# Four graph layers in one kernel: a reordered diffusion, the last products in column halves, the attention input built inside the heads' block, and table loads moved into two norms

## The chip, the cores and the metric

The kernel runs on one Trainium2 chip, on 8 cores. Each core handles one batch element of `x` (1024 nodes of 64 features, float32) and loads the whole adjacency matrix and all weights for itself; the cores don't talk to each other. The metric is the device time of the slowest core in microseconds (us). The engines are called as the profile calls them: PE is TensorE (matrix products), DVE is VectorE, ACT is ScalarE, POOL is GpSimd, SP issues the transfers.

## The reference

Four layers follow each other. Each adds its result to its input and normalises every node over its 64 features.

```python
x = layernorm(x + L0(x, adj, embedding, weight, bias))
x = layernorm(x + L1(x, net_params, adj))
x = layernorm(x + L2(x, adj, Wh, bh, W_out, b_out))
x = layernorm(x + L3(x, H, adj, W, W_ind, a_node, a_gn, a_ge, fcW, fcb, av))

# L0: node-specific weights over three diffusion orders
As = [I, A, 2*A@A - I]
out = sum_k einsum('bni,nio->bno', As[k] @ x, embedding . weight[:, k]) + embedding @ bias
# L1: two times z = relu((A @ z) @ W_l)
# L2: 8 heads h = x@Wh; s = (h @ h.T) * adj, zeros -> -1e16; softmax(s) @ h + b;
#     leaky_relu; then one more such layer on the 1024 joined features
# L3: hypergraph attention over 64 edges: for each edge e
#     all_he = elu(beta_e*h + (1-beta_e)*agg_e); g = sum_e coef[n,e] * all_he[e,n]
#     and a learned mixture of g with adj/deg @ (x @ W_ind)
```

## The kernel before

The state `xn` lies in SBUF as 8 chunks of 128 nodes by 64 features. PSUM is divided once for all layers: two tiles `wide0`, `wide1` of 1024 columns, a tile `pair` of 1024, and `spare`, whose halves are `bank_u` and `bank_m`. The program is a row of blocks. In a block every engine has its own list of instructions, in the order in which it is written, with explicit semaphores between the engines; at the end of a block all engines meet, and only then does the next begin. Nothing is scheduled by a planner: what stands first on an engine runs first.

**Layer 0** (`node_weight_convolution`, L51). PE turns `xn`, then multiplies it with the transposed adjacency chunk by chunk as the chunks arrive (`diffuse`, L41, 16 products of 512 columns in pairs that share the array). The product, turned back, is `cheb1`. The second diffusion (L146) takes `cheb1`. `times_weights(j, orders)` (L110) makes, for one pair j of the 4 node pairs, the products of three orders with the raw weights, each 1024 columns wide for both members of the pair. Before, PE waits at L139 for the weights and the embedding, does order 0 of pair 0, then the second diffusion, then orders 1 and 2, then pairs 1 to 3. DVE multiplies each result of 1024 columns by the embedding (L186) and adds up over 16 (L188), eight times, and adds the result to `x` (L191).

**Norms** (`layer_norm`, L309). DVE and ACT alternate on `xn`; ACT loads the table for the square root first (L330), and two of the norms also let PE and ACT do some side work (`products`, `read_products`). After the norms behind layers 1 and 2 a block of its own (`retire_semaphores`, L1210) lets POOL clear the used semaphores.

**Layer 2** (`turn_input` L708, `attention_pass` L375). `turn_input` is a block of its own: ACT loads the table for the exponential, PE turns `xn` (L730), ACT copies it to `xt_halves` (L718), PE doubles it with `fold_twice` (L734), ACT and DVE copy the halves of `xt` (L720, L725). Then the heads' block: PE makes the keys of head 0 (L501), ACT copies them (L585), PE makes scores (L426), and from then on every step has a multiplication by the adjacency on DVE (L613), a fill and a shift with the row maximum (L620, L625), an exponential on ACT (L546), eight transposes on PE (L438), their copies on ACT (L557) and the weighted sum on PE (L451). There are 64 steps for the heads and 8 for the output layer.

**Layer 3** (`hypergraph_attention`, L759). After its preparation it loops over 32 edge pairs e. DVE gates (L1114), ACT does a relu and an exponential (L1011, L1013), POOL adds the two (L1059, called u in the code), DVE multiplies the sum with the spread coefficients (L1168, called p), and PE adds up over the edges (L911).

## Time and profile before

| | us |
|---|---|
| median of 3 runs | 529.85 (529.81 to 530.16) |
| the profiled execution, its own time | 528.38 |
| its span on the slowest core (core 0) | 526.6 |
| spans of the 8 cores | 523.2 to 526.6 |
| PE busy / DVE busy / ACT busy / POOL busy | 439.0 / 379.8 / 282.3 / 92.7 |

The parts of the span on core 0, from the starts of their first instructions: layer 0 from 0 to 64.4, norm 0 to 69.5, layer 1 to 91.2, norm 1 to 97.1 (with the block that clears semaphores), layer 2 to 387.1, norm 2 to 393.0, layer 3 to 518.5, norm 3 and the store to 526.6.

```profile
PE   4589587478999999999999999967839789999981
DVE  0007966289987979888888989149464799999954
PEclk9879979599999999999999999998977899999985
DMA  7979100140000000000000000000005000000000
```

Each digit is the busy share of 1/40 of the span (13.2 us) in tenths; PEclk is the clock granted to TensorE in tenths of full speed (10 would be 2.4 GHz, 5 is 1.2 GHz), DMA the mean busy share of the core's 16 DMA engines. The long plateaus are the attention heads and the edge loop. The dips lie at the seams between the layers.

### The profile page before, as it was taken

The numbers are of one execution on the slowest core, as the hardware profiler recorded it, in microseconds if no ns is written. First come the engines' busy times: TensorE is split into PE (matmuls) and PEld (weight loads), VectorE is DVE, ScalarE is ACT, GpSimd is POOL, SyncE is SP. The second block draws the span as 40 slices with busy tenths as digits, with TensorE's granted clock in tenths as the row PEclk, the third lists the DMA queues.
The fourth block names the chain that finished last, engine by engine and source line by source line (L and its number), as shares of the span: only waits on it lengthen the run. The fifth ranks groups of instructions, "written<-read, shape, count | busy, mean of one in ns | idle before, by whom it ended". The sixth has DMA issues, their size and how long they took to land. (4 is left out here: it accounts for less than half of the span.)

```text
span 526.6 us, 6616 instructions; the slowest of 8 cores (523.2 to 526.6 us)
## 1 busy us (share of the span) xinstructions
PE 439.0 (83%) x2478; PEld 213.9 (41%) x2478; DVE 379.8 (72%) x510; ACT 282.3 (54%) x431; POOL 92.7 (18%) x53
## 2 busy tenths in 40 slices
PE   4589587478999999999999999967839789999981
PEld 1224233134545545454545555624623432343321
DVE  0007966289987979888888989149464799999954
ACT  1000011347776767767676777517632396989921
POOL 1000000000000000000000000000012367889940
PEclk9879979599999999999999999998977899999985
DMA  7979100140000000000000000000005000000000
GB/s 218 252 135 303 63 7 0 37 123 1 1 1 1 1 1 0 2 2 0 1 1 0 1 2 0 1 1 0 1 12 150 0 1 0 1 1 1 0 1 20
DMA packets 13615, 17.70 MB, mean 34 GB/s; under 512 B 8960, under 2 KB 10240, under 8 KB 13456
## 3 DMA queue, kind: packets, MB, share of 16 engines
q1 hardware_dynamic: 13584, 17.28, 12.1%
q8 instruction: 20, 0.33, 0.3%
q14 instruction: 11, 0.09, 0.1%
HBM read 17.02 MB, written 0.26 MB: 33 GB/s over the span
## 5 line engine op out<-in xcount | busy, mean ns | idle before, releaser
L613 DVE TENSOR_TENSOR l_scaled_scores<-wide,adj_rows 128x1024 f32<-128x1024 f32 x72 | 88.0, 1222 | 20.5 <-PE wide L426 19.9
L546 ACT ACTIVATE l_probs<-l_probs,l_neg_max 128x1024 f32<-128x1024 f32 x72 | 82.8, 1150 | 33.4 <-DVE l_neg_max L625 33.4
L557 ACT ACTIVATE l_probs_t<-pair 128x512 f32<-128x512 f32 x144 | 77.8, 592 | 31.6 <-PE pair L438 31.4
L438 PE MATMUL pair<-ident,l_probs 128*128 128x128 f32 x576 | 78.9, 280 | 15.8 <-ACT l_probs_t L557 7.2
L625 DVE CUSTOM_DVE_ANT_0 l_probs<-l_scaled_scores,l_probs 128x1024 f32<-128x1024 f32 x72 | 87.7, 1218 | 0.1
L438 PEld LDWEIGHTS pair<-ident,l_probs 128*128 128x128 f32 x576 | 62.1, 141 | 55.6 <-ACT l_probs L546 30.4
L426 PE MATMUL wide<-l_keys,l_xt 64*128 64x512 f32 x256 | 73.2, 652 | 0.7 <-ACT l_keys L585 0.7
L451 PE MATMUL spare<-l_probs_t,xn 128*64 128x256 f32 x480 | 65.0, 392 | 0.0
L620 DVE TENSOR_SCALAR l_probs<-l_scaled_scores 128x1024 f32<-128x1024 f32 x72 | 53.1, 738 | 7.7 <-PE pair L438 7.6
L451 PEld LDWEIGHTS spare<-l_probs_t,xn 128*64 128x64 f32 x480 | 29.1, 136 | 47.6 <-issue 33.7
L1114 DVE SCALAR_TENSOR_TENSOR adj_rows<-l_hT,l_agg_e,wide 128x1024 f32<-128x1024 f32 x32 | 40.8, 1278 | 2.4 <-PE wide L902 1.7
L1011 ACT ACTIVATE adj_rows<-adj_rows,l_nagg_e 128x1024 f32<-128x1024 f32 x32 | 36.7, 1146 | 8.2 <-DVE adj_rows L1114 7.8
L705 POOL TENSOR_TENSOR l_h2t<-l_h2t,l_mix_part 128x512 f32<-128x512 f32 x6 | 7.6, 1270 | 165.5 <-ACT l_mix_part L581 165.5
L330 ACT ACT_TABLE_LOAD x4 | 5.1, 1283 | 53.3 <-PEq L83 40.1
L1059 POOL TENSOR_TENSOR adj_rows<-adj_rows,l_leaky 128x1024 f32<-128x1024 f32 x11 | 26.8, 2432 | 9.2 <-ACT l_leaky L1013 8.0
L1059 POOL TENSOR_TENSOR adj_rows<-adj_rows,l_masked 128x1024 f32<-128x1024 f32 x11 | 26.2, 2386 | 6.7 <-ACT l_masked L1013 5.2
L426 PEld LDWEIGHTS wide<-l_keys,l_xt 64*128 64x128 f32 x256 | 19.9, 189 | 17.7 <-issue 14.9
L902 PE MATMUL wide<-l_beta_s,l_pick 128*128 128x512 f32 x64 | 23.5, 455 | 3.2 <-DVE adj_rows L1114 2.7
L902 PE MATMUL wide<-l_c_s,l_pick 128*128 128x512 f32 x64 | 23.2, 443 | 2.9 <-DVE l_beta_tanh L1168 1.3
L1059 POOL TENSOR_TENSOR adj_rows<-adj_rows,l_alphaT 128x1024 f32<-128x1024 f32 x10 | 23.9, 2390 | 4.1 <-DVE l_beta_tanh L1168 1.4
L902 PEld LDWEIGHTS wide<-l_beta_s,l_pick 128*128 128x128 f32 x64 | 10.2, 196 | 27.3 <-DVE adj_rows L1114 22.1
L1168 DVE TENSOR_TENSOR l_weighted<-adj_rows,wide 128x1024 f32<-128x1024 f32 x16 | 19.5, 1217 | 2.4 <-POOL adj_rows L1059 1.1
(261 smaller groups left out, 534.1 us busy)
## 6 DMA issues: line engine op xcount, KB each, us to landing
adjT<-in_adjT SPq DMA_DIRECT2D x8, 512.0 KB, 10.0
adj_rows<-in_adj SPq DMA_DIRECT2D x8, 512.0 KB, 9.7
adjT_early<-in_adjT SPq DMA_DIRECT2D x1, 2048.0 KB, 9.8
l_adjT_late<-in_adjT SPq DMA_DIRECT2D x1, 2048.0 KB, 9.8
l_w_raw<-in_weight SPq DMA_DIRECT2D x2, 768.0 KB, 18.4
l_whT<-in_WhT SPq DMA_DIRECT2D x2, 256.0 KB, 20.0
l_wh<-in_Wh SPq DMA_DIRECT2D x2, 256.0 KB, 4.7
l_maskT<-in_HT SPq DMA_DIRECT2D x2, 256.0 KB, 3.9
```

The source lines that it names most:

```text
L426: last = nc.tensor.matmul(half_of(k.wide[q % 2], h), a.xt[tile_of(h), c % 2, (c // 2) * P:(c // 2 + 1) * P], keys(i)[tile_of(h), :], start ...
L438: last = nc.tensor.transpose(k.pair[:, mc * P:(mc + 1) * P], a.probs[q % 3][:, mc * P:(mc + 1) * P], k.ident[:, :])
L451: last = nc.tensor.matmul(ctx_bank(n)[tile_of(t), g * 2 * P:(g + 1) * 2 * P], values(block), a.probs_t[g][:, block, t * 2 * P:(t + 1) * 2 ...
L546: nc.scalar.activation(a.probs[q % 3][:, :], a.probs[q % 3][:, :], ACT.Exp, bias=a.neg_max[:, col:col + 1], scale=-1.0, accum_out=a.sums[: ...
L557: nc.scalar.activation(a.probs_t[n % 2][:, h * G:(h + 1) * G, turned_columns(c)], turned_block[:, h * G:(h + 1) * G, :], ACT.Copy).then_in ...
L613: nc.vector.tensor_tensor(by_parity(a.scaled_scores[q % 2][:, :]), by_parity(k.wide[q % 2][:, :]), adj_by_parity(q % NC), ALU.mult).then_i ...
L620: nc.vector.tensor_scalar(a.probs[q % 3][:, :], a.scaled_scores[q % 2][:, :], 0.0, MASKED, ALU.is_equal, ALU.mult).then_inc(filled, 1)
L625: nc.vector.tensor_tensor_reduce(out=a.probs[q % 3][:, :], in0=a.scaled_scores[q % 2][:, :], in1=a.probs[q % 3][:, :], scale=-1.0, scalar= ...
L902: last = nc.tensor.matmul(half(rows_of[kind, e], h), both, half(src, h), start=True, stop=True)
L1011: nc.scalar.activation(r_t[e % 3], w_t[e % 3], ACT.Relu, bias=nagg_e[:, e:e + 1], scale=-1.0).then_inc(r_done, 1)
L1059: nc.gpsimd.tensor_tensor(u_t[e % 2], r_t[e % 3], e_t[e % 3], ALU.add).then_inc(u_done, 1)
L1114: nc.vector.scalar_tensor_tensor(out=w_t[e % 3], in0=hT[:, :], scalar=agg_e[:, e:e + 1], in1=rows_of["beta", e][:, :], op0=ALU.subtract, o ...
```

## The change

Five edits. (1) In layer 0 the second diffusion stands before the wait for the weights, and order 0 of pair 0 follows it. (2) The products of the last pair are made column half by column half, each half with its own signal, and DVE takes them in halves of 512 columns. (3) `turn_input` is gone. The heads' block turns `xn` itself, ACT and DVE copy half of it each to `xt_halves`, and the doubled input comes straight from `xn` by products with the identity (`double_input`), half of them before and half behind the keys of head 0. (4) The blocks that clear semaphores are gone: POOL clears them within norms 1 and 2, and in these ACT loads the table for the exponential right behind the square root. (5) In layer 3 the last of POOL's 32 additions is done by DVE, ahead of the last but one multiplication.

```diff
                     for i in orders:
-                        for col in range(CH):
+                        for col in parts:
...
+                pe.wait_ge(cheb1_act, 1)
+                pe.wait_ge(cheb1_dve, 1)
+                diffuse(nc, k, cheb1, prod[1], range(NC)).then_inc(prod_ready, 1)
                 pe.wait_ge(w_loaded, 16 * 3)
...
-                times_weights(0, (0,))
-                pe.wait_ge(cheb1_act, 1)
-                pe.wait_ge(cheb1_dve, 1)
-                diffuse(nc, k, cheb1, prod[1], range(NC)).then_inc(prod_ready, 1)
-                times_weights(0, (1,))
+                times_weights(0, (0, 1))
...
-                for j in range(1, G):
+                for j in range(1, G - 1):
...
+                pe.wait_ge(y_read, 2 * (G - 2))
+                for col in range(CH):
+                    times_weights(G - 1, range(K), (col,)).then_inc(y_ready, 1)
...
+                for n in range(2 * CH):
+                    col, t = divmod(n, 2)
+                    c, own = NC - 2 + t, slice(col * O // CH, (col + 1) * O // CH)
...
+                    nc.vector.tensor_tensor(weighted[t][:, own, :], y[(G - 1) % 2][t][:, col * 512:(col + 1) * 512].rearrange("p (o d) -> p o d", d=D), emb_b, ALU.mult).then_inc(y_read, 1)
+                    dve.wait_ge(y_read, NC - 1 + n)
+                    nc.vector.reduce_sum(summed[:, c, own], weighted[t][:, own, :], axis=AX_X).then_inc(summed_ready, 1)
...
                 nc.scalar.activation(std[:, :], var[:, :], ACT.Sqrt).then_inc(std_ready, 1)
+                if then_exp:
+                    nc.scalar.preload_act_table(ACT.Exp)
                 if products is not None:
...
+            if retired:
+                @block.gpsimd
+                def _(pool):
+                    nc.clear_and_free_semaphores(retired)
...
+            def double_input(t):
+
+                for c in range(t, NC, 2):
+                    for half in range(2):
+                        last = nc.tensor.matmul(k.wide[1][tile_of(half), t * H2 + c // 2 * P:t * H2 + (c // 2 + 1) * P], k.xn[:, c, 0, :], k.ident[:, :], start=True, stop=True)
+                last.then_inc(input_doubled, 1)
+
             if not out:
+                for j in range(G):
+                    last = nc.tensor.transpose(k.wide[0][:, j // 2 * H2 + j % 2 * P:j // 2 * H2 + (j % 2 + 1) * P], k.xn[:, 2 * j:2 * j + 2, 0, :].rearrange("p c f -> p (c f)"), k.ident[:, :])
+                last.then_inc(input_turned, 1)
+                double_input(0)
+                pe.wait_ge(halves_act, 1)
+                pe.wait_ge(halves_dve, 1)
                 nc.tensor.matmul(k.bank_m, a.gram[:, 0, :], a.xt_halves[:, :], start=True, stop=True).then_inc(first_keys, 1)
+                double_input(1)
+                pe.wait_ge(xt_act, 1)
             for q in range(4):
+                if q == 1 and not out:
+                    pe.wait_ge(xt_dve, 1)
...
-        turn_input(nc, k, a)
...
-                for e in range(EP):
+                for e in range(EP - 1):
                     pool.wait_ge(e_done, e + 1)
...
+                    if e == EP - 2:
+                        dve.wait_ge(e_done, EP)
+                        dve.wait_ge(p_done, EP - 2)
+                        nc.vector.tensor_tensor(u_t[(EP - 1) % 2], r_t[(EP - 1) % 3], e_t[(EP - 1) % 3], ALU.add).then_inc(last_u_done, 1)
...
-        layer_norm(nc, k, "_2", spread_degrees, copy_degrees)
-        retire_semaphores()
+        layer_norm(nc, k, "_2", spread_degrees, copy_degrees, retired=retired_semaphores(), then_exp=True)
```

On PE in layer 0 (`cheb0T`, `cheb1T`, `cheb2T` are the turned orders, `l_cheb` is `cheb1`), the difference of the order is:

```order
 L46 MATMUL spare<-adjT,xn 64x512 x10
 L137 MATMUL pair<-ident,l_cheb1T 128x128 x4
+L46 MATMUL spare<-adjT,l_cheb 64x512 x16
 L116 MATMUL wide<-l_w_raw,l_cheb0T 128x512 x4
-L46 MATMUL spare<-adjT,l_cheb 64x512 x16
 L116 MATMUL wide<-l_w_raw,l_cheb1T 128x512 x4
 L116 MATMUL wide<-l_w_raw,l_cheb2T 128x512 x4
```

The 16 products of the second diffusion moved ahead of the first four that need the weights; nothing was added.

On PE at the entry of layer 2, before (L730 and L734 are `turn_input`, L501 the keys, L426 the scores, the branches are ends and beginnings of blocks):

```order
L215 UNCONDITIONAL_BRANCH
L727 UNCONDITIONAL_BRANCH
L730 MATMUL wide<-ident,xn 128x128 x4
L734 MATMUL wide<-l_xt_halves,l_fold_twice 128x512 x2
L713 UNCONDITIONAL_BRANCH
L413 UNCONDITIONAL_BRANCH
L501 MATMUL spare<-l_xt_halves,l_gram 128x512
L426 MATMUL wide<-l_keys,l_xt 128x512 x4
```

and now (L530 turns, L525 is `double_input`, L535 the keys, L447 the scores):

```order
L227 UNCONDITIONAL_BRANCH
L434 UNCONDITIONAL_BRANCH
L530 MATMUL wide<-ident,xn 128x128 x4
L525 MATMUL wide<-ident,xn 64x128 x8
L535 MATMUL spare<-l_xt_halves,l_gram 128x512
L525 MATMUL wide<-ident,xn 64x128 x8
L447 MATMUL wide<-l_keys,l_xt 128x512 x4
```

One block boundary went, the two products with `fold_twice` went, and 16 small ones came, which need `xn` and no copy.

On ACT around the end of norm 2, before (L306 copies the spread degrees, L987 the turned input of layer 3):

```order
L334 ACTIVATE ln_std<-ln_var 128x8
L306 ACTIVATE rdeg_halves<-pair 128x512
L322 UNCONDITIONAL_BRANCH
L983 UNCONDITIONAL_BRANCH
L985 ACT_TABLE_LOAD
L987 ACTIVATE l_xt<-wide 128x256
```

and now:

```order
L346 ACTIVATE ln_std<-ln_var 128x8
L348 ACT_TABLE_LOAD
L318 ACTIVATE rdeg_halves<-pair 128x512
L334 UNCONDITIONAL_BRANCH
L999 UNCONDITIONAL_BRANCH
L1002 ACTIVATE l_xt<-wide 128x256
```

The table load moved from the beginning of layer 3 into the norm, ahead of the copy of the degrees.

## Rows read from the trace of the kernel before

**Rows 1.** Busy time of the engines in the heads' steady stretch, core 0.
```profile
core 0: us, PE busy (x) PEld busy (x) DVE busy (x) ACT busy (x) POOL busy (x), PEclk, DMA share, GB/s
136.00:351.00 215.00, 204.11 (x1396) 110.06 (x1396) 170.62 (x236) 146.48 (x255) 8.23 (x7) 1.00 0.00 1
```
**Rows 2.** Timeline, layer 0: start us, us, engine, line, what, [idle before <-releaser].
```profile
23.86 0.43 DVE L175 COPY l_cheb<-pair 128x256 f32<-128x256 f32 x1 [8.35 <-PE pair L137]
28.21 3.79 PE L116 MATMUL wide<-l_w_raw,l_cheb0T 64*128 64x512 f32 x8 [4.39 <-DMA l_emb<-in_emb]
```
**Rows 3.** Busy time by stretch in layer 0, columns as in rows 1.
```profile
28.21:31.93 3.72, 3.72 (x9) 1.19 (x9) 0.00 (x0) 0.00 (x0) 0.00 (x0) 0.50 0.93 207
31.93:39.40 7.47, 7.47 (x36) 2.35 (x34) 0.00 (x0) 0.00 (x0) 0.00 (x0) 0.95 0.53 101
```
**Rows 4.** Timeline of core 3, the same place as rows 2.
```profile
25.62 0.42 DVE L175 COPY l_cheb<-pair 128x256 f32<-128x256 f32 x1 [8.52 <-PE pair L137]
28.76 2.08 PE L116 MATMUL wide<-l_w_raw,l_cheb0T 64*128 64x512 f32 x4 [3.18 <-DMA l_emb<-in_emb]
```
**Rows 5.** Span and mean granted clock of core 3.
```profile
core 3: 525.4 us, clock 0.933
```
**Rows 6.** Timeline, the last pair of layer 0 on DVE.
```profile
58.51 1.23 DVE L186 TENSOR_TENSOR l_weighted<-pair,l_emb 128x1024 f32<-128x1024 f32 x1 [0.28 <-PE spare L116]
```
**Rows 7.** Timeline, from norm 1 to the first scores, and a price from layer 3.
```profile
95.35 0.69 DVE L358 TENSOR_TENSOR xn<-xn,ln_rstd 128x512 f32<-128x512 f32 x1
97.17 1.09 PE L730 MATMUL wide<-ident,xn 128*128 128x128 f32 x4 [7.05 <-PEq L1212]
...
101.20 0.69 DVE L725 COPY l_xt<-wide 128x512 f32<-128x512 f32 x1 [5.16 <-PE wide L734]
102.21 2.04 PE L501 MATMUL spare<-l_xt_halves,l_gram 128*128 128x512 f32 x2 [1.06 <-PEq L713]
...
104.94 3.38 PE L426 MATMUL wide<-l_keys,l_xt 64*128 64x512 f32 x8 [0.69 <-ACT l_keys L585]
107.07 1.23 DVE L613 TENSOR_TENSOR l_scaled_scores<-wide,adj_rows 128x1024 f32<-128x1024 f32 x1 [5.17 <-PE wide L426]
...
405.06 1.09 PE L871 MATMUL wide<-l_alphaT,xn 128*64 128x128 f32 x16 [0.65 <-DVE l_alphaT L1081]
```
**Rows 8.** Busy time by stretch at the entry of layer 2, columns as in rows 1.
```profile
99.00:101.20 2.20, 2.08 (x4) 0.50 (x4) 0.00 (x0) 0.02 (x1) 0.00 (x0) 0.50 0.00 0
...
107.00:108.00 1.00, 1.00 (x6) 0.15 (x2) 0.93 (x1) 0.00 (x0) 0.00 (x0) 0.61 0.99 246
```
**Rows 9.** Timeline, the end of norm 2 and the beginning of layer 3.
```profile
390.32 0.58 ACT L306 ACTIVATE rdeg_halves<-pair 128x512 f32<-128x512 f32 x1
...
391.28 0.69 DVE L358 TENSOR_TENSOR xn<-xn,ln_rstd 128x512 f32<-128x512 f32 x1
...
392.99 1.28 ACT L985 ACT_TABLE_LOAD   x1 [2.09 <-PEq L1212]
...
393.34 4.37 POOL L1046 CAST l_pick<-fold 128x1024 fp32r<-128x1024 f32 x4 [55.61 <-POOLq L1212]
393.39 1.27 DVE L1065 TENSOR_SCALAR l_mask<-l_h_rows 128x512 f32<-128x512 f32 x1
...
394.58 0.41 DVE L1067 COPY l_xt<-wide 128x256 f32<-128x256 f32 x1
```
**Rows 10.** Timeline, the end of the edge loop, and POOL behind one DVE addition.
```profile
463.57 2.83 POOL L1059 TENSOR_TENSOR adj_rows<-adj_rows,l_leaky 128x1024 f32<-128x1024 f32 x1
...
502.14 2.37 POOL L1059 TENSOR_TENSOR adj_rows<-adj_rows,l_leaky 128x1024 f32<-128x1024 f32 x1
...
...
506.87 1.22 DVE L1168 TENSOR_TENSOR l_weighted<-adj_rows,wide 128x1024 f32<-128x1024 f32 x1 [1.10 <-POOL adj_rows L1059]
```
**Rows 11.** DVE instructions of tile `l_coef`: durations in ns, first and last start.
```profile
L1124 DVE TENSOR_TENSOR l_coef<-l_lg,l_fill x1: 691/691/691, 412.7 to 412.7; 128x512 f32<-128x512 f32 x1
...
L1155 DVE TENSOR_TENSOR l_coef<-xn,l_ind_rows x1: 1277/1277/1277, 462.9 to 462.9; 128x512 f32<-128x512 f32 x1
```

More of the change, by code:

```diff
@@ L177, in _ @@
                 nc.vector.scalar_tensor_tensor(out=turned_orders[2][:, :], in0=prod[1], scalar=2.0, in1=turned_orders[0][:, :], op0=ALU.mult, op1=ALU.subtract).then_inc(cheb2T_ready, 1)
-                for c in range(NC):
+                for c in range(NC - 2):
                     j, t = divmod(c, 2)
@@ L1208, in sem, with retired_semaphores @@
             return in_use[-1]
-        def retire_semaphores():
-            with nc.Block() as block:
-                @block.gpsimd
-                def _(pool):
-                    nc.clear_and_free_semaphores(in_use)
+        def retired_semaphores():
+            before = list(in_use)
             in_use.clear()
+            return before
         k.sem = sem
```

59 lines of the change are left out of this document (25 added, 34 removed).

## The prediction

> **What bounds the kernel now.** I read the page's busy shares by slice first: PE is at nine tenths almost everywhere, with dips where layers meet. In the steady stretch of the heads PE is busy for 204.1 of 215 us at full clock [rows 1]; nothing in the change touches it, so a microsecond won ahead of the heads arrives at the end only if the whole rhythm shifts with it. The chain of waits at the very end is norm 3 alone and says nothing about the seams. So I went through the timeline at the five places that the diff touches, and asked at each which wait ends last. The sums are made against the profiled execution: span 526.6, its own time 528.38, so 1.8 lies around the span. The runs' median is 529.85, 1.5 above that execution; I take the gains off the median.
>
> **Edit 1, the second diffusion ahead of the weights.** `cheb1` is complete at 23.86 + 0.43 = 24.29, but PE begins again at 28.21, released by the landing of the embedding [rows 2]. For 3.9 us it has nothing to do, while the second diffusion has all it needs: the adjacency is in SBUF, since the first diffusion used it. The change fills the gap with that diffusion. The work up to the first finished pair is the same set of products; only the order differs, and the diffusion (7.5 us in the row of 31.93 to 39.40) covers the rest of the wait for the weights. Both orders begin at the low clock: the first 3.7 us were granted 0.50, 1.2 GHz, and the next stretch 0.95, so PE worked about 4.5 us before it had 2.4 GHz [rows 3]. The change starts colder work earlier, not more of it. If the clock returned a microsecond or two later in relation to the start, half of that would be lost. Gain on core 0: 28.21 - 24.29 = 3.9. The metric is the slowest core, however. On core 3 the same gap is 28.76 - 26.04 = 2.7 [rows 4], its span 525.4 [rows 5]. Core 0 would come down to 526.6 - 3.9 = 522.7, core 3 to 525.4 - 2.7 = 522.7. With eight cores near each other one will draw worse than its neighbours; I take 3.5, bounds 2.4 and 4.2.
> The transfers issued in this stretch are not moved. The later consumers of loads come 3.5 us sooner; in the page's slices the DMA engines are down to a tenth in the fifth (53 to 66 us) and still in the two behind it, and layer 1, the first reader of what came last, begins at 69.5; 3.5 us sooner it still has its data.
>
> **Edit 2, the last pair in halves.** PE finishes pair 3 when DVE has just finished pair 2: DVE waits only 0.28 us before its first multiplication of 1.23 [rows 6]. That is all a half signal can save. The price is eight DVE instructions in place of four. A 512-column addition costs 691 ns [rows 11], a 1024-column one of this kind 1.23, so 8 x 0.69 - 4 x 1.23 = 0.6 more. DVE's instructions overlap a little at their ends, and that overlap comes twice as often. I take a loss of 0.2, bounds a loss of 0.5 and a gain of 0.28. DVE is what ends the layer here, so this counts in full.
>
> **Edits 3 and 4 at norm 1 and the entry of layer 2.** Before, norm 1's last instruction ends at 95.35 + 0.69 = 96.04 and DVE gets its first scores at 107.07 [rows 7]: 11.0 us, all at 1.2 GHz, since the clock is 0.50 at 99 to 101 and rises only within 107 to 108 [rows 8]. This is a chain: boundary, clearing of semaphores, boundary, transposes, copy, doubling, copies, boundary, keys, copy, scores.
> Now: one boundary, which costs 102.21 - (101.20 + 0.69) = 0.32 from the copy's end to PE's start. Four transposes 1.1. The first eight small products of `double_input`: the nearest row is eight 128x128 products on column tiles at full clock, 1.09 [rows 7]; at half clock at most 2.2. I take 1.8, since part of a record is its tail. The copies to `xt_halves` lie beside them. Keys 2.04. Second eight, 1.8 again, beside which ACT copies the keys (an ACT copy of this size ends well within 1.8). First scores until DVE starts: 107.07 - 104.94 = 2.13. Sum at the low clock: 0.3 + 1.1 + 1.8 + 2.0 + 1.8 + 2.1 = 9.1, a gain of 1.9 even if the clock never rises.
> But PE now works with hardly a gap, where it had several before, 1.06 and 0.69 us among them. At layer 0 the clock rose after 4.5 us of unbroken work [rows 3]. The same here leaves 9.1 - 0.3 - 4.5 = 4.3 us of the chain at 2.4 GHz, worth half, 2.1. Together 4.0. With a rise two microseconds later it is 3.0. Between these I take 3.6, bounds 1.9 and 4.6. Behind the first scores DVE is the pace for the first steps, and everything follows in step. The clearing on POOL lies beside a norm in which POOL does nothing, and the table load of 1.28 follows the square root, beside the DVE work that ends the norm: both hidden. If that cover failed, the load would cost at most the 1.28 that it costs now.
>
> **Edit 4 at norm 2.** Here the block that clears semaphores goes as well: norm 2's DVE work ends at 391.28 + 0.69 = 391.97, and layer 3 begins at 392.99 [rows 9], so 1.02, of which 0.32 stays. But ACT gets a load of 1.28 ahead of its copy of the degrees, which began at 390.32. It would now end at 390.32 + 1.28 + 0.58 = 392.2, 0.2 to 0.3 behind DVE, and the block waits for it. Layer 3 begins near 392.6: gain 0.35. The load that disappears from layer 3 hides there already: ACT is done with it at 394.27, while DVE's copy of the other half of the turned input starts at 394.58, behind the mask instruction of 1.27, and PE needs both. Bounds: 0.1, and 0.8 if the mask gets by sooner (below).
>
> **Edit 5, the last addition on DVE.** POOL takes 2.37 for an addition. Its last one ends just before the last multiplication at 506.87, for which DVE waited 1.10 [rows 10]. On its face the move saves about 1.1, this wait: a DVE instruction takes 1.22 where POOL takes 2.37, and nothing but the last addition keeps the last multiplication. The trace speaks against it. L1155 is a DVE addition of two SBUF operands, 512 columns, in the middle of the edge loop, and takes 1277 ns; L1124, alike in kind and size but with POOL idle, takes 691 [rows 11]. And the POOL addition behind it takes 2.83 instead of 2.37 [rows 10]. So each waited for the other. The new addition stands ahead of the last but one multiplication, which itself needs POOL's addition of 502.14 to 504.51; so DVE comes to it while POOL works. If it must wait for that, it runs from 504.5 to 505.7, the two multiplications follow from 505.65 and 506.85, and the last starts where it started before. Gain 0, bounds -0.3 and 1.1; I take 0 since L1155 is the row nearest to it.
> The Trainium skill bears on this twice. "GPSIMD Engine Reference", Engine selection, sends an elementwise addition to VectorE since GpSimd is about 2x slower with two inputs; the rows agree on the durations (2.37 against 1.22), and by that rule alone the sum would be 1.1 larger. "SBUF — State Buffer", Who interferes with whom, says that a VectorE instruction with two SBUF inputs contends with a GpSimd instruction that reads SBUF and that whoever issues first keeps the shared pair for the whole instruction; by it the gain is nil, and L1155's 1277 against 691 agrees.
>
> **Sum.** 3.5 - 0.2 + 3.6 + 0.35 + 0 = 7.25. 529.85 - 7.25 = 522.6. The profiled execution would be near 521.1, its span near 519.3.
>
> **The rivals.**
> *The clock stays low at the entry of layer 2.* For it: PE was busy there for 2.08 of 2.20 us and still at 0.50 [rows 8], and small products may not count like large ones. Against it: the gaps go. Only 1.9 of the 3.6 is won, less 0.1: 524.4.
> *The tail and the mask pay as well.* DVE's addition isn't held, or is held for less, and in layer 3 the mask passes ahead of POOL's first cast. The two start 50 ns apart (393.34 and 393.39) [rows 9], and the mask takes 1.27 for 512 columns where it has to wait; a small shift turns their order, and then PE's transposes (1.1 from the block's start) release the copy, 0.45 sooner. 522.6 - 1.1 - 0.45 = 521.05, so 521.1. Against it: L1155.
> *No gain arrives.* What is won ahead is waited for again, at a load or at the entry of a block. The page's transfers are quiet from the fifth slice to layer 2, which excludes nearly all of it. 529.85.
> *Slower: the heads' rhythm.* PE's idle time in the steady stretch is 215 - 204.1 = 10.9 us over 56 steps, 0.2 a step [rows 1]. The first scores now come soon after each other, at another clock, and another offset between PE, ACT and DVE can settle in which PE's handoffs are exposed twice as long. That costs 10.9 - 7.25 = 3.65 net: 533.5. It decides from an idle time of 18.2 us, 0.32 a step. Against it: PE's order of instructions from the first scores on is the same, and DVE, the pace of the first steps, sets the offset anew.
>
> **How the numbers follow.** Forecast 0.56 (its own range 521.2 to 524.1), low clock 0.16, tail and mask 0.17, no gain 0.04, slower 0.04; 0.03 is for what I don't see. About 0.2% is what a measurement of this kernel can tell from no change, 1.06 us. Faster: 0.92; within: 0.04; slower: 0.04. The range takes in the first three cases with the spread of term one over the cores and a late or early clock: 520.0 to 525.4.
>
> **What would show it.** In the trace of the changed kernel: the diffusion starts within 0.1 us of `cheb1`'s copies, and the first DVE multiplication of layer 0 comes 3.9 us sooner on core 0. The stretch from it to the end of layer 0 is 0.2 longer. From norm 1's last instruction to the first scores on DVE 7.0 to 8.0 us, with the clock at 1.00 before the second scores. Norm 2 ends with the copy of the degrees, not with DVE. DVE's addition shows about 2.4 us, or its start at 504.5 in today's times. The prediction is wrong if PE shows a new wait for a load in layer 0, if the idle time of PE in the heads' stretch differs from 10.9 by more than 2, or if the entry of layer 2 takes more than 9.2.

## The result, and the profile after

The changed kernel takes 522.54 us (median of 4 runs, 522.03 to 523.40) against 530.0 for the kernel before in the same comparison: ratio 0.9861, 95% interval 0.9844 to 0.9878. The forecast was 522.6. The profiled execution took 522.36, its span is 520.3. Here and below, medians and ratios leave out the runs in which one die took over 1% longer than the other at a lower clock, and those over 1.5% above the fastest run of the same kernel.

The number is right; the way to it is not the one that I had forecast. The view of spans and granted clocks by core, columns core, span, mean granted TensorE clock, says so first:

```profile
core 2: 511.4 us, clock 0.957
...
core 4: 520.3 us, clock 0.942
```

Before, all eight lay between 523.2 and 526.6, with a median of 525.3. Now they lie between 511.4 and 514.4, but for core 4; the median is 513.25, 12 us less. The slowest gained 6.3, the typical one nearly twice that. (Over the cores of all four runs the median is 514.2.) The page's slices, which answer to those shown of before (core 4 here):

```profile
PE   5699586769999999999999998866839679999981
PEclk9889878799999999999999999989968899989996
```

The seams are still there, in slices 5 to 9 and 25 to 33, only shorter. I cut the program at the same instructions in both traces, on each core; each entry is the least and the most over the eight cores:

| stretch | before | after | gain forecast |
|---|---|---|---|
| end of `cheb1` to first DVE multiplication | 16.93 to 19.80 | 12.63 on seven cores, 14.76 on core 4 | 3.5 |
| from there to the end of layer 0 | 21.04 | 21.16 | -0.2 |
| norm 0's end to norm 1's end (layer 1) | 24.80 to 26.91 | 24.80 to 26.81 | 0 |
| norm 1's end to first scores on DVE | 11.03 | 6.81 to 7.53 | 3.6 |
| first to 64th scores (heads) | 218.96 to 219.15 | 218.95 to 218.97 | 0 |
| 64th to 72nd scores (output pass) | 44.25 | 44.26, 45.67 on cores 0, 4, 6 | 0 |
| norm 2's end on DVE to `masked` | 5.28 | 4.53 | 0.35 |
| `masked` to last gating | 102.2 to 103.6 | 102.3 to 102.6, 104.1 to 104.2 on cores 0, 4, 6 | 0 |
| last gating to last product p | 7.28 | 7.07 | 0 |
| `g` to the start of norm 3 | 7.19 to 9.27 | 7.18 | 0 |

**Layer 0.** Timeline of core 2 (start, length, engine, line, what, [idle before <- releaser]), with a row of busy times behind it (stretch, length, busy time of PE, PEld, DVE, ACT and POOL with instruction counts, granted clock, DMA share, GB/s):

```profile
22.20 0.42 DVE L177 COPY l_cheb<-pair 128x256 f32<-128x256 f32 x1 [6.17 <-PE pair L137]
22.77 7.09 PE L46 MATMUL spare<-adjT,l_cheb 128*64 128x512 f32 x32 [0.61 <-DVE l_cheb L177]
35.26 1.23 DVE L188 TENSOR_TENSOR l_weighted<-wide,l_emb 128x1024 f32<-128x1024 f32 x1 [4.67 <-PE wide L116]
...
21.20:29.79 8.59, 7.67 (x36) 3.06 (x37) 0.42 (x1) 0.64 (x2) 0.00 (x0) 1.00 0.94 178
```

The diffusion starts 0.15 us behind the copy, where PE waited 3.9 us for the embedding [rows 2], and the granted clock is 1.00, 2.4 GHz, all through. Before, the same stretch began with 3.7 us at 0.50 [rows 3]: PE had stood still. Core 4, the slowest, in the same views:

```profile
22.06 1.08 PE L46 MATMUL spare<-adjT,xn 128*64 128x512 f32 x4 [2.63 <-DMA adjT<-in_adjT]
24.99 0.42 DVE L177 COPY l_cheb<-pair 128x256 f32<-128x256 f32 x1 [9.26 <-PE pair L137]
25.56 9.22 PE L46 MATMUL spare<-adjT,l_cheb 128*64 128x512 f32 x32 [0.61 <-DVE l_cheb L177]
40.17 1.23 DVE L188 TENSOR_TENSOR l_weighted<-wide,l_emb 128x1024 f32<-128x1024 f32 x1 [4.67 <-PE wide L116]
...
23.60:28.10 4.50, 3.66 (x10) 1.57 (x12) 0.42 (x1) 0.57 (x2) 0.00 (x0) 0.50 0.90 145
```

The last chunk of the adjacency landed late, PE stood still for 2.63 us, and behind that it worked at 0.50, 1.2 GHz: 9.22 us for 16 products (32 records) that take 7.09 elsewhere. So core 4 ends this stretch 4.9 us behind core 2 (40.17 against 35.26), 2.8 by the load and 2.1 by the clock.

**Entry of layer 2**, timeline of core 4, to be read beside [rows 7]:

```profile
92.56 0.69 DVE L377 TENSOR_TENSOR xn<-xn,ln_rstd 128x512 f32<-128x512 f32 x1
93.58 1.09 PE L530 MATMUL wide<-ident,xn 128*128 128x128 f32 x4 [6.25 <-PEq L334]
94.59 1.98 PE L525 MATMUL wide<-ident,xn 128*64 128x128 f32 x16
96.50 1.93 PE L535 MATMUL spare<-l_xt_halves,l_gram 128*128 128x512 f32 x2
98.36 1.09 PE L525 MATMUL wide<-ident,xn 128*64 128x128 f32 x16
99.38 1.99 PE L447 MATMUL wide<-l_keys,l_xt 64*128 64x512 f32 x8
100.56 1.22 DVE L655 TENSOR_TENSOR l_scaled_scores<-wide,adj_rows 128x1024 f32<-128x1024 f32 x1 [0.37 <-PE wide L447]
```

From 93.25 to 100.56 are 7.31 us. By starts the steps are 0.33, 1.01, 1.91, 1.86, 1.02 and 1.18; forecast at the low clock were 0.3, 1.1, 1.8, 2.0, 1.8 and 2.1. The same sixteen small records take 1.98 us the first time and 1.09 the second: the clock came back in between, at 98.15, 4.6 us after PE's start.

**Norm 2 and layer 3**, timeline of core 4, beside [rows 9]:

```profile
385.32 1.28 ACT L348 ACT_TABLE_LOAD   x1
386.18 0.69 DVE L377 TENSOR_TENSOR xn<-xn,ln_rstd 128x512 f32<-128x512 f32 x1
386.62 0.60 ACT L318 ACTIVATE rdeg_halves<-pair 128x512 f32<-128x512 f32 x1
387.49 4.37 POOL L1061 CAST l_pick<-fold 128x1024 fp32r<-128x1024 f32 x4 [56.27 <-POOLq L334]
...
387.88 0.93 DVE L1080 TENSOR_SCALAR l_mask<-l_h_rows 128x512 f32<-128x512 f32 x1
```

ACT's copy ends at 387.22, 0.35 behind DVE, and holds the boundary, as forecast. But the mask takes 0.93 in place of 1.27: POOL's cast now starts 0.39 ahead of it, where before the two started within 0.05.

**The last addition**, timeline of core 4, beside [rows 10]:

```profile
498.20 2.38 POOL L1074 TENSOR_TENSOR adj_rows<-adj_rows,l_leaky 128x1024 f32<-128x1024 f32 x1
499.52 2.14 DVE L1182 TENSOR_TENSOR adj_rows<-adj_rows,l_masked 128x1024 f32<-128x1024 f32 x1
...
501.58 1.21 DVE L1190 TENSOR_TENSOR l_beta_tanh<-adj_rows,wide 128x1024 f32<-128x1024 f32 x1
```

DVE's addition ends at 501.66, 1.08 behind the end of POOL's (500.58). The DVE multiplication of this size behind it takes 1.21; I take the rest for waiting. **The heads** kept their rhythm, busy times of core 4, in the stretch that answers to [rows 1]:

```profile
129.50:344.50 215.00, 204.47 (x1390) 109.88 (x1388) 170.55 (x236) 146.49 (x255) 8.23 (x7) 0.99 0.00 1
```

PE's idle time is 10.5 us, before 10.9. That stretch isn't all heads, though, as I had taken it: the 64th scores start at 326.0 in the trace of before. Its first 190 us, which are heads alone, have 184.77 us of PE both times, 5.2 us idle; the rest is the entrance of the output layer.

### The profile page after: what moved, and what is told of

It is laid out like the page before. It is cut to its first block and busy times, and to the rows that moved or that the text cites. A ratio compares the mean times of both kernels' runs of the same rounds, so it can differ in the third digit from the quotient of the medians.

```text
span 520.3 us, 6649 instructions; the slowest of 8 cores (511.4 to 520.3 us)
## 1 busy us (share of the span) xinstructions
PE 438.2 (84%) x2506; PEld 214.2 (41%) x2506; DVE 382.6 (74%) x516; ACT 282.3 (54%) x431; POOL 90.4 (17%) x52
## 5 line engine op out<-in xcount | busy, mean ns | idle before, releaser
L447 PE MATMUL wide<-l_keys,l_xt 64*128 64x512 f32 x256 | 72.0, 640 | 0.2 <-DVE l_scaled_scores L655 0.2
L447 PEld LDWEIGHTS wide<-l_keys,l_xt 64*128 64x128 f32 x256 | 19.3, 184 | 15.6 <-issue 13.2
L1074 POOL TENSOR_TENSOR adj_rows<-adj_rows,l_masked 128x1024 f32<-128x1024 f32 x10 | 23.9, 2388 | 7.2 <-ACT l_masked L1028 5.7
L918 PEld LDWEIGHTS wide<-l_beta_s,l_pick 128*128 128x128 f32 x64 | 10.0, 194 | 28.3 <-DVE adj_rows L1129 22.2
```

The costliest lines, as they stand in the source:

```text
L447: last = nc.tensor.matmul(half_of(k.wide[q % 2], h), a.xt[tile_of(h), c % 2, (c // 2) * P:(c // 2 + 1) * P], keys(i)[tile_of(h), :], start ...
L918: last = nc.tensor.matmul(half(rows_of[kind, e], h), both, half(src, h), start=True, stop=True)
L1074: nc.gpsimd.tensor_tensor(u_t[e % 2], r_t[e % 3], e_t[e % 3], ALU.add).then_inc(u_done, 1)
```

## The experiments

My theory after the comparison: the stages did what the diff says, but closing the gap in layer 0 gives more than the gap, because PE doesn't stand still and keeps its clock; the slowest core then pays elsewhere, by a draw of when the adjacency lands and where the clock falls. The main rivals: the gain of layer 0 is itself only a draw; core 4 has a reason of its own; the low clock at the seams is what the slowest core pays, and can be bought off with extra work on PE. The core median below is that over the spans of all cores in the runs of a kernel that count; the kernel before had 526.2, 525.6 and 526.2 beside the three groups of experiments that ran together, with times of 531.25, 529.5 and 531.4.

### Edit 1 alone

```diff
-                times_weights(0, (0,))
-                pe.wait_ge(cheb1_act, 1)
-                pe.wait_ge(cheb1_dve, 1)
-                diffuse(nc, k, cheb1, prod[1], range(NC)).then_inc(prod_ready, 1)
-                times_weights(0, (1,))
+                times_weights(0, (0, 1))
```

with the two waits and the diffusion put ahead of the wait for the weights.

> The kernel before with edit 1 alone: the second diffusion ahead of the weights' products. Theory 'gap and clock' (the edit closes the gap in front of the weights and, since PE no longer stands still there, keeps TensorE at 2.4 GHz on most cores): from the end of `cheb1`'s copies to the first multiplication of layer 0 on DVE 12.6 us on the cores whose granted clock stays at 1.00, 14 to 15 on those that draw 1.2 GHz, in place of 16.9 to 19.8; the median core gains 4 to 6 us, and the slowest 3.5 to 6: time 524 to 526.5. Rival 'gap only', as forecast: 2.4 to 4.2 on every core, time near 526.4, and the 12.6 us seen with the whole change need the other edits too. Rival 'the start of the run': the gain in layer 0 is only a different draw of when the loads land; then the table by core shows 16 to 19 us on some cores again.

Measured: 525.7 us against 531.25, ratio 0.9901 (0.9871 to 0.9932), core median 520.3. From `cheb1` to the first multiplication 12.63 on five cores, 13.81, 13.83 and 14.50 on the others; the rest of layer 0 at 21.04, the entry of layer 2 at 11.03 and the last products at 7.28, all as before. The diffusion takes 7.09 us on core 3 and 8.96 on core 1:

```profile
27.23 8.96 PE L46 MATMUL spare<-adjT,l_cheb 128*64 128x512 f32 x32 [0.61 <-DVE l_cheb L174]
```

"Gap and clock" holds: edit 1 alone gives 12.63, which the gap alone (3.9 on core 0, 2.7 on core 3 [rows 2, 4]) can't. The rest can be added up. Busy times of core 3 before, in the gap and behind it:

```profile
26.04:28.45 2.41, 0.00 (x0) 0.00 (x0) 0.00 (x1) 0.00 (x0) 0.00 (x0) 1.00 0.35 68
28.76:31.88 3.12, 3.12 (x8) 1.18 (x8) 0.00 (x0) 0.00 (x0) 0.00 (x0) 0.50 0.59 140
```

The clock was 1.00 when the gap began and 0.50 behind it; 3.12 us at half the clock lost 1.56. With the gap of 2.72 that is 4.28, and 16.93 - 12.63 = 4.30. On core 0 3.72 us at 0.50 and 7.47 at 0.95 [rows 3] lost 1.86 and 0.37; with the gap of 3.92 that is 6.15, and 18.77 - 12.63 = 6.14. But on core 0 the clock had fallen at 22.5 already, behind waits for chunks of the adjacency, and the gap only kept it low. It was so on five of the eight cores before (0, 1, 4, 6, 7). Such an early fall still comes with edit 1: here on cores 1, 2 and 7, the three above 12.63. How many cores have it is a draw.

In time the edit gives 5.3 us by the ratio (its interval is 3.6 to 6.9) and 5.9 by the core median, where I had 3.5. In the one profile no core is back at 16 us.

### The last pair whole

```diff
-                for col in range(CH):
-                    times_weights(G - 1, range(K), (col,)).then_inc(y_ready, 1)
```

with pair 3 back in the loop of the others and DVE's eight instructions for it back to four.

> The changed kernel with the last pair of layer 0 handed over whole again, in four DVE instructions in place of eight. Theory as forecast (the halves cost 0.2 us, since DVE waits only 0.28 us at this place): the stretch from layer 0's first DVE multiplication to its end falls from 21.16 to 21.04, nothing else moves, time 522.4, not to be told from 522.5. Rival 'the halves save what they say': that stretch becomes 0.3 to 0.6 longer.

Measured: 21.04 on all eight cores in place of 21.16, and no other stretch moved beyond what differs from core to core; time 522.9, ratio 0.9863 (0.9819 to 0.9907). The halves cost 0.12 us, as the sign of the forecast (-0.2) said.

### The attention input in a block of its own

```diff
+        turn_input(nc, k, a)
         attention_pass(nc, k, a, k.HEADS, "_heads_", prefetch=adjT)
```

with the turning and doubling taken out of the heads' block, and no table load in `turn_input`.

> The changed kernel with the attention input turned in a block of its own again, ahead of the heads; the clearing of semaphores and the table load stay where the change put them. Theory 'one chain at both clocks': norm 1's end to the first scores on DVE takes 10.2 to 11.0 us in place of 6.8 to 7.5, all of it at 1.2 GHz, and the time goes up by 3 to 3.7: 525.5 to 526.2. Rival 'the clearing was the larger part': with it still gone, the stretch stays under 9 us and the time under 524.5. Third: the clock alone, if PE's gaps return but the stretch is granted 1.00, 8.5 us.

Measured: 10.08 or 10.09 on all eight cores, time 525.7 (ratio 0.9912, 0.9870 to 0.9954). Timeline of core 0, entry of layer 2:

```profile
89.12 0.69 DVE L377 TENSOR_TENSOR xn<-xn,ln_rstd 128x512 f32<-128x512 f32 x1
90.13 1.09 PE L757 MATMUL wide<-ident,xn 128*128 128x128 f32 x4 [6.24 <-PEq L334]
91.91 2.08 PE L761 MATMUL wide<-l_xt_halves,l_fold_twice 64*128 64x512 f32 x4 [0.69 <-ACT l_xt_halves L745]
...
95.05 2.04 PE L529 MATMUL spare<-l_xt_halves,l_gram 128*128 128x512 f32 x2 [1.06 <-PEq L741]
97.78 3.54 PE L447 MATMUL wide<-l_keys,l_xt 64*128 64x512 f32 x8 [0.69 <-ACT l_keys L613]
99.90 1.22 DVE L641 TENSOR_TENSOR l_scaled_scores<-wide,adj_rows 128x1024 f32<-128x1024 f32 x1 [5.18 <-PE wide L447]
```

The 0.95 us from 11.03 to 10.08 are the clearing of semaphores, 0.81 (from norm 1's end to PE's start 1.13 before, 0.32 here), and the table load, 0.13: before, PE waited 0.82 us for ACT's first copy, which the load held, here 0.69. The merged chain is worth 2.6 to 3.3 (10.08 to 6.81 to 7.53). The gaps of 0.69, 1.06 and 0.69 us are back, and the scores take 3.54 for eight records where they take 1.99 in the merged chain: the clock has not come back. What I had not expected: on seven of eight cores the output pass now takes 45.66 or more, and on six the stretch to the last gating is 105.1 to 105.2. In this one profile a seam that is 3 us longer goes with another output pass, some 220 us later.

### The table load back in layer 3

```diff
-        layer_norm(nc, k, "_2", spread_degrees, copy_degrees, retired=retired_semaphores(), then_exp=True)
+        layer_norm(nc, k, "_2", spread_degrees, copy_degrees, retired=retired_semaphores())
```

> The changed kernel with the table load for Exp back at the head of layer 3 in place of the end of norm 2; norm 2 still clears its semaphores inside. Theory 'the load inside the norm holds its end by 0.35 us and buys the order of mask and cast': norm 2 ends 0.3 us sooner, layer 3's mask instruction takes 1.27 us again or 0.93 as now, and from norm 2's end on DVE to `masked` 4.5 to 4.9 us; time 522.3 to 522.9, no difference that can be measured. Rival 'the load is on the path in layer 3': ACT's first copy starts 1.28 us later than PE's transposes end, and `masked` comes at 5.3 to 5.8 us: time 523.3 to 523.8.

Measured: from norm 2's end on DVE to `masked` 4.20 on all cores, in place of 4.53. Timeline of core 3:

```profile
383.18 0.69 DVE L377 TENSOR_TENSOR xn<-xn,ln_rstd 128x512 f32<-128x512 f32 x1
384.15 1.28 ACT L1001 ACT_TABLE_LOAD   x1 [1.36 <-PEq L334]
384.16 4.37 POOL L1062 CAST l_pick<-fold 128x1024 fp32r<-128x1024 f32 x4 [54.53 <-POOLq L334]
...
384.55 0.93 DVE L1081 TENSOR_SCALAR l_mask<-l_h_rows 128x512 f32<-128x512 f32 x1
385.40 0.41 DVE L1083 COPY l_xt<-wide 128x256 f32<-128x256 f32 x1
385.45 0.39 ACT L1003 ACTIVATE l_xt<-wide 128x256 f32<-128x256 f32 x1
```

The load hides in layer 3 as well (ACT's copy at 385.45 starts 0.05 behind DVE's), so the place in norm 2 costs 0.33 for nothing. My expectation was right that the load held the norm, and wrong that it bought the order of mask and cast: the mask takes 0.93 here too. The cast starts with the block (384.16), where before it started 0.35 behind ACT's first instruction [rows 9], behind POOL's block of clearing; that this is why the order is safe now is argued, not tried. The edit at norm 2 is thus 1.08 for the block that went, less 0.33 for the load. Two runs count, 520.89 and 522.67, too few for a ratio.

### The last addition back on POOL

```diff
-                    if e == EP - 2:
-                        dve.wait_ge(e_done, EP)
-                        dve.wait_ge(p_done, EP - 2)
-                        nc.vector.tensor_tensor(u_t[(EP - 1) % 2], r_t[(EP - 1) % 3], e_t[(EP - 1) % 3], ALU.add).then_inc(last_u_done, 1)
```

> The changed kernel with all 32 additions of the edge loop on POOL again. Theory 'the two engines wait for each other there' (as forecast, DVE's addition brings next to nothing): from the last but one product's start to the last product's start 7.28 us in place of 7.07, so 0.2 lost, the rest of the kernel unchanged, and the stretch from `g` to the start of norm 3 stays at 7.18, since this edit does not touch the clock. Rival 'the move is worth its 1.1 us': 8.1 us or more in that stretch. Second rival: the 0.2 us move the clock's fall, and the stretch behind `g` takes 8.3 us again.

Measured: 7.28 to 7.30 in place of 7.07, 521.77 in its one run. Timeline of core 3, the last two products:

```profile
494.72 1.22 DVE L1183 TENSOR_TENSOR l_beta_tanh<-adj_rows,wide 128x1024 f32<-128x1024 f32 x1 [1.27 <-POOL adj_rows L1074]
...
497.04 1.22 DVE L1183 TENSOR_TENSOR l_weighted<-adj_rows,wide 128x1024 f32<-128x1024 f32 x1 [1.10 <-POOL adj_rows L1074]
```

The two waits of 1.27 and 1.10 add up to 2.37, and the move to DVE saves 0.22 of them: an addition held until POOL is done replaces them. The stretch behind `g` stays at 7.19: its gain of up to 2.1 us is not this edit's.

### Extra products between the loads

```diff
+                    if c >= 3:
+                        nc.tensor.matmul(k.pair[:, 0:512], k.ident[:, :], k.at[:, c - 1, 0:512], start=True, stop=True)
                     pe.wait_ge(adj_loaded[c], 16)
```

> The changed kernel with one extra product of 128x512 on PE (its result is not used) ahead of each wait for a chunk of the adjacency from the fourth on, in the first diffusion. Theory 'the spread of layer 0 is the clock' (PE stands still for a late chunk, and falls to 1.2 GHz): with the extra products the second diffusion is granted 1.00 on more cores, from `cheb1` to the first DVE multiplication 12.6 on all or nearly all, the slowest core gains up to 2 us: time 521 to 522.5; where the chunks come early, the extra products cost at most 5 x 0.22 = 1.1 us ahead of `cheb1`. Rival 'the spread is the arrival of the load': 14 to 15 us still shows on one or two cores, and the time goes up by 0.5 to 1.

Measured: 12.63 on all eight cores, and 523.7 us, ratio 0.9887 (0.9841 to 0.9934), where the changed kernel has 0.9861. In the other twelve profiles with edit 1 in them it is 12.63 on three to seven of eight cores, so the spread of the second diffusion is the clock; that half of the theory holds. The price was wrong: timeline of PE, core 5,

```profile
16.44 1.08 PE L46 MATMUL spare<-adjT,xn 128*64 128x512 f32 x4
17.45 1.13 PE L127 MATMUL pair<-adjT,ident 128*128 128x512 f32 x2
```

One extra product is two records and 1.06 us, as much as a whole chunk, not 0.22 (which is half a product of the diffusion: 7.09 us for 16 products, 32 records); five of them put `cheb1` 3 to 5 us later on most cores (ACT's copy starts at 24.5 to 27.9; in the changed kernel at 20.9 to 23.2). Bought so, the clock costs about as much as it gives or more: the interval of the ratio takes in the changed kernel's.

### Extra products in the norms, too many

```diff
+                    for _ in range(busy):
+                        nc.tensor.matmul(k.wide[0][:, 0:P], k.ident[:, :], k.ident[:, :], start=True, stop=True)
```

in the norms, and the same behind the last pair of layer 0.

> The changed kernel with extra products of 128x128 on PE whose result is not used: 38 behind the last pair of layer 0, 20 in norm 0, 32 in norm 1, 14 in norm 2, where PE has nothing to do. Theory 'the clock at the seams is most of what is left': TensorE stays at 2.4 GHz over the norms, layer 1 takes 22 to 24 us in place of 24.8 to 26.8, norm 1's end to the first scores 4 to 5 us in place of 7, and the time falls by 3 to 6: 516.5 to 519.5. Rival 'the fall comes all the same': extra products at 1.2 GHz take 0.24 us each, outlast the norms by 2 to 4 us, and the time goes up to 525 to 528. Second rival: the clock is saved here and falls a little later, in the heads or in layer 1's tail, and the time does not move (522 to 523).

Measured: 526.1 us, ratio 0.9919 (0.9892 to 0.9945). Timeline of core 0, the end of layer 0:

```profile
50.54 8.75 PE L158 MATMUL wide<-ident 128*128 128x128 f32 x76
```

A product costs 0.23 us at the full clock (I had 0.24 for the low one), and 38 of them hold the block's end until 59.3, while DVE was done at 56.4. Norm 0 becomes 8.02 (from 5.12). No theory is tested by that, it is a mistake of size; but the clock did stay at 1.00 in norm 0 and from norm 1's end to the first scores on all cores, and four cores paid 47.1 to 47.5 us in the output pass.

### Both small losses removed

The last pair whole, and the table load in layer 3: the two diffs above together.

> The changed kernel with the last pair of layer 0 whole again and norm 2's table load back in layer 3, both at once. Theory 'terms add': layer 0 0.12 shorter, norm 2's end to `masked` 4.20 in place of 4.53; together 0.45 below the changed kernel, 522.1, not to be told from it by the time alone, but seen on every core in the stages. Rival: the two shift the fall of the clock in the output pass or in layer 3, and cores move by 1.4 us either way.

Measured: 518.6 and 519.9 in the two runs that count, ratio 0.9791 (0.9745 to 0.9837). Layer 0 at 21.04, `masked` at 4.20, as the terms say, but the time is 3 us better. I ran it again, beside the changed kernel.

### The changed kernel again

> The changed kernel itself once more, for the spread. Theory 'the slowest core is a draw' (when the adjacency lands, and where TensorE falls to 1.2 GHz): each run has another slowest core, spans of the cores from 511 to 521 with the median core near 513.5 to 515.5, the time 521.5 to 524. Rival 'one core is slow for a reason of its own' (core 4 was the slowest in the first profile): it is core 4 again.

Measured: 521.39 us (520.66 to 528.03, six runs), ratio 0.9838 (0.9795 to 0.9881), core median 516.4. The slowest core was 5, 5, 1, 1, 6 and 4: a draw. In the profile core 5 is the slowest at 518.6, with nothing wrong behind `cheb1`; it spends 31.4 us of its span outside the stretch from `cheb1` to the end of norm 3, where core 4 spends 26.5. Its loads came late. This profile also shows a clock that no earlier one had, core 0, a stretch of layer 0:

```profile
44.00:56.00 12.00, 12.00 (x48) 5.24 (x46) 10.11 (x9) 0.00 (x0) 0.00 (x0) 0.81 0.93 304
```

PE is busy for 12 of 12 us at a granted 0.81, neither of the two levels. Every core that had it took 21.9 to 23.8 for the weights of layer 0 in place of 21.04 to 21.16. All four kernels that ran together on this chip show it, and none of the ten profiles before: it belongs to the chip or the moment, not to an edit. The Trainium skill, "TensorE: Matmul & The Clock Gate", in Seeing it yourself, describes a peak-current limit of 13/16 of the clock for a whole die once three of its cores run dense products; the level agrees with 0.81. Here it held for 6 to 15 us in layer 0 alone, and in one of the four profiles two cores of a die kept 1.00 while the other two had it.

### Both small losses removed, again

> The changed kernel with the last pair whole and the table load in layer 3, again, since its two undisturbed runs gave 518.6 and 519.9. Theory 'terms add': the stages are 0.45 shorter, and the median over more runs is 521 to 522.5, so 0.3 to 1 below the changed kernel in the same call. Rival 'more than the terms': below 520, with a cause that the stages must then show.

Measured: six runs of 518.1, 518.7, 520.8, 526.0, 526.1 and 526.2 us, core median 515.2. The ratio, 0.9775 (0.9737 to 0.9813), takes the lower three, with a median of 518.73. But in each of the upper three it is one core alone that stands out, at 524.0 or 524.1, and the two dies lie within 1% of each other. That is a draw of the same kind as the run of 528.0 of the changed kernel above, which does count there. With all six on both sides the medians are 523.4 here and 521.4 there, so the times don't show that this kernel is faster. The core median, 515.2 against 516.4, is 1.2 us lower, of which the two terms explain 0.12 and 0.33. Part of the rest is seen in the stages. On the cores that pay 45.67 in the output pass, the stretch from `masked` to the last gating takes 104.1 to 104.3 with the load in norm 2 (nine of eleven such cores, over the two profiles of the changed kernel and three that differ from it elsewhere), and 101.7 to 103.1 with the load in layer 3 (seven of seven cores, three profiles). With extra products in the norms the split is gone: 104.2 to 105.3 on six such cores although the load is in layer 3. Core 4, the slowest of the first profile, is one of the nine. So without extra products 1 to 2.5 us on such cores go with the place of the load. That the shift of 0.33 us is the cause, and not something else that goes with the load's place, was not tried.

### Extra products, right-sized

> The kernel of the run before in this call, with extra products of 128x128 (result not used) on PE: 24 behind the last pair of layer 0, 10 in norm 0, 19 in norm 1, none in norm 2. The larger filling held PE 2.9 us too long in norm 0 and 3.3 in norm 1, since each product takes 0.23 us at the full clock. Theory 'right-sized, the clock is pure gain': norm 0 back at 5.12, norm 0's end to norm 1's end 24.8 on every core (from 24.8 to 26.9), norm 1's end to the first scores 5.1 to 5.6 us (from 6.8 to 7.5), so 1.5 to 4 us a core: time 517 to 519.5. Rival 'the fall moves elsewhere': the clock falls for longer in the output pass (47.5 us there in place of 44.3, as on four cores of the larger filling), the gain is spent, 520.5 to 523.

Measured: 522.07 us, ratio 0.9825 (0.9796 to 0.9855), core median 515.9. That is 3.3 above the lower three runs of the same kernel without the extra products, but between the medians of all six (523.4) and of the changed kernel (521.4): in the time they neither gain nor lose. The local steps came true on most cores: norm 0 back at 5.12 on seven, norm 1's end at 24.80 on seven, the first scores after 5.16 on six. And the lowest span of all kernels, 509.0. But the output pass takes 46.3 to 47.5 on four cores. Busy times of core 2: from the end of layer 0 into the heads, then three stretches that follow each other around the beginning of the output pass:

```profile
54.00:104.00 50.00, 41.24 (x276) 24.60 (x275) 36.97 (x60) 15.43 (x25) 0.29 (x1) 1.00 0.13 45
...
325.50:329.50 4.00, 1.90 (x20) 0.86 (x16) 0.69 (x1) 1.11 (x1) 0.00 (x0) 1.00 0.00 0
329.50:339.70 10.20, 8.39 (x20) 2.79 (x20) 2.57 (x3) 1.20 (x2) 0.00 (x0) 0.50 0.01 2
339.70:357.70 18.00, 12.42 (x72) 6.47 (x72) 17.97 (x27) 10.63 (x19) 0.00 (x0) 1.00 0.00 0
```

The rival holds: with the clock saved at the seams, it falls for 10.2 us in the output pass, where PE, busy in 8.4 of these 10.2 us, is what the others wait for. Ahead of the fall PE works thinly, 1.90 of 4.00 us: the output layer begins with short products, each behind a wait for DVE or ACT. In the changed kernel the same core had 3.4 us of the low clock, later in the pass, again behind a thin stretch (1.98 of 4.00 us):

```profile
340.70:344.70 4.00, 1.98 (x10) 0.57 (x7) 4.00 (x6) 1.24 (x2) 0.00 (x0) 1.00 0.00 0
344.70:348.10 3.40, 3.40 (x12) 1.61 (x10) 3.40 (x6) 2.08 (x4) 0.00 (x0) 0.50 0.00 0
```

There it costs nothing: DVE is busy throughout, and the pass takes 44.25 us, as on the cores of before on which the clock didn't fall.

### Extra products in norm 1 alone

> As the run before, but with the 19 extra products in norm 1 alone. Theory: the stretch from norm 1's end to the first scores takes 5.1 to 5.6 us in place of 6.8 to 7.5, layer 1 stays at 24.8 to 26.9, time 519 to 521. Rival 'too late': the clock has already fallen when norm 1 starts, the 19 products take 0.47 us each and end 4 us behind the norm: 524 to 526. Second rival: the output pass pays it back, 521 to 523.

Measured: 522.22 us, ratio 0.9832 (0.9797 to 0.9866), core median 516.5. The entry takes 5.16 on six cores, so the clock had not fallen before norm 1. Six of eight cores pay 47.3 to 47.5 in the output pass. This is the second rival of the expectation: the output pass pays it back, and it does so without the extra products in layer 0 and norm 0.

## Why the prediction came out right in its number and not in its steps

**Edit 1 (3.5, bounds 2.4 to 4.2).** The step that failed. I priced the gap and treated the clock only as a risk ("if the clock returned a microsecond or two later ... half of that would be lost"). The row of 3.7 us at 0.50 [rows 3] stood there and could be read the other way: the gap is what made the clock low behind it (cores 2, 3 and 5) or kept it low (the other five). Without it the diffusion runs at 2.4 GHz on seven cores (on three to seven in the later profiles; a late chunk can still bring the low clock). (It starts 0.15 us behind the copy; I had said within 0.1.) Core by core the stretch is 3.1 to 7.2 us shorter; alone, the edit gives 5.3 to 5.9 us of time, above my upper bound of 4.2, though the interval of the ratio reaches down to 3.6. The sign on core 0, 3.9 us sooner, was 6.14.

**The sum against the slowest core.** I took the gains off the slowest core's time and expected the cores to stay as near to each other as before (3.4 us). They spread to 9. The term that is missing is the draw. Core 4 against core 2: 2.8 us from the late chunk and 2.1 from the clock behind it in layer 0, 1.4 in the output pass, 1.8 in the edge loop, the rest in small parts. Of the 12 us of the median core 1.3 is a draw too, loads that landed sooner than in the profile of before (the span outside the stretch from `cheb1` to norm 3's end has a median of 26.9 after and 28.3 before). The median core gained 4.8 us more than the 7.25 of my sum, and the slowest core now lies 7.1 above the median where it lay 1.3 above it, 5.8 more. The two errors nearly cancel, and the rest is that the runs' median lay 1.5 above the profiled execution before and 0.2 after; 522.6 against 522.54 is luck.

**Edit 2 (-0.2).** Held: -0.12, on every core and both ways round.

**Edits 3 and 4 at norm 1 (3.6, bounds 1.9 to 4.6).** Held: 3.5 to 4.2, the merged chain 2.6 to 3.3, the clearing 0.81 and the table load 0.13. The clock came back after 4.6 us of nearly unbroken work on core 4 (3.6 to 5.1 on the eight cores) where I had taken 4.5 from layer 0, so the rival in which it stays low is excluded.

**Norm 2 (0.35).** Mis-sized: 0.75. The 0.33 that ACT's load costs was right; the block that went was worth 1.08 and not 0.70, because the cast no longer meets the mask at its start. That is the mask part of the rival "the tail and the mask pay as well", 0.4 where I had 0.45.

**Edit 5 (0).** Nearly: 0.22 us. The reason given holds, DVE's addition shows 2.14 us and ends 1.08 behind POOL's. By the rule of the "SBUF — State Buffer" page, Who interferes with whom, in the Trainium skill the gain is nil; the trace agrees but for the 0.22.

**Not in the sum.** The stretch behind `g` went from 7.2 to 9.3 to 7.18 on every core (0 to 2.1 us). It stays there with the last addition on POOL, and returns in the kernel with edit 1 alone (7.2 to 9.5), so it comes with the later edits. I take it for the clock, which was low for 2 to 8 us of that stretch in that kernel and for 0.7 to 2.0 in the changed one; before, it was low for 1.0 and 2.3 us on the two cores with 7.19, 4.1 or 4.2 on the five with 8.3 to 8.4 and 8.0 on the one with 9.27. Taking back edit 2, edit 3, the load at norm 2 or edit 5, each by itself, leaves 7.18 or 7.19, so none of them alone is what it needs. The clearing inside the norms is left, or several edits together; that was not tried.

**Heads.** Right: first to 64th scores take 218.95 to 218.97 us, PE's idle time in the forecast's stretch is 10.5, and the rival of a slower rhythm is excluded. The reading behind that rival was off: half of the 10.9 us belongs to the entrance of the output layer, and the heads have 5.2 us idle over 52 steps, 0.1 a step and not 0.2. I had read that entrance as steady, and it is where the clock falls.

## What to carry over

When a wait ahead of PE goes, look at the granted clock of what follows it: if it was low there, the wait cost its own length and the slow start behind it, unless the clock had fallen ahead of the wait. When the metric is the slowest of many cores, work out the typical core and the spread apart, from the table of cores and not from the profile of one. And judge work added to keep a clock up by the whole trace: here the local steps did on most cores what they should (5.16 us in place of 7), and the output pass took it back. When single cores decide the time, look at the runs that a comparison leaves out too: three of six made a kernel look 2.7 us faster.

## What was unexpected of the hardware

- The low clock shows up behind the thin stretch, not in it. In the output pass PE was busy for 3.40 of 3.40 us and for 8.4 of 10.2 us at 0.50, but in the 4 us ahead of the two falls only for 1.98 and 1.90 us. All 100 falls in the output pass, over the cores of the fourteen profiles, look like that: 1.8 to 2.3 of the last 4 us busy, and no single idle time above 1.3 us. PE didn't stand still for long there, it had several waits of up to about a microsecond in a row.
- The falls have two places. At 19 to 22 us behind the 64th scores a fall costs 1.4 to 3.3 us, at 30 to 31 us nothing, and on some cores there is none. A kernel with a seam 3 us longer, and those with one 2 us shorter, paid on four to seven of eight cores, the changed kernel on two or three. What decides between the places stays open.
- A third level, 0.81, for 6 to 15 us in layer 0 with PE fully busy, in the four profiles taken on one chip and in none of the other ten.
- An extra product with a 128x512 operand took 1.06 us at full clock, one with 128x128 took 0.23, two records each. A product of the diffusion, also 512 columns, takes 0.44 (7.09 for 16), where two share the array.

The last pair whole and the second table load left in layer 3 are each better by what the stages show on every core, 0.12 and 0.33 us. By its times the kernel with both is not shown to be faster than the changed kernel: of its ten runs five lie at 518.1 to 520.8, three at 526.0 to 526.2 and two above 547; the ten of the changed kernel lie between 520.7 and 528.0.
